# Row maxima copied from PSUM into the query stack, a softmax divided behind its value product, and two output projections in whole float32

**Profiler page.** One profiled execution on the slowest core, in us unless ns is written; L12 is line 12 of the kernel. 1 busy time (PEld: TensorE's weight loads), 2 busy tenths in 40 slices (PEclk: granted clock), 3 DMA queues, 4 the chain that ended last, 5 costly groups with the idle time before them and its releaser, 6 DMA issues.

```text
span 3991.3 us, 58259 instructions
## 1 busy us (share of the span) xinstructions
PE 3393.3 (85%) x19406; PEld 2516.8 (63%) x19406; DVE 2720.8 (68%) x8320; ACT 2003.3 (50%) x3683; POOL 1021.1 (26%) x1554
## 2 busy tenths in 40 slices
PE   2798888888888874789999999999999884799998
PEld 1566666666666652567777777777777653566665
DVE  5577777877877754356666667766666653588886
ACT  3355555555555542234444444444444443477776
POOL 1133433333433332112222222222222210000000
PEclk8899999999999986899999999999999976799999
DMA  6444444344444302134444444444444432000010
GB/s 180 68 84 85 74 77 80 76 91 80 75 76 79 63 16 74 32 74 70 84 86 86 85 86 85 84 82 84 82 84 86 75 70 85 1 32 32 32 32 22
DMA packets 207497, 284.23 MB, mean 71 GB/s; under 512 B 50977, under 2 KB 135970, under 8 KB 198370
## 3 DMA queue, kind: packets, MB, share of 16 engines
q1 hardware_dynamic: 207202, 280.52, 35.3%
HBM read 179.49 MB, written 96.73 MB: 69 GB/s over the span
## 4 chain that ended last, share of the span: by engine, by line
PE 63%; DMA 13%; DVE 9%; ACT 6%; issue 4%; POOL 3%; SPq 2%; POOLq 0%; ACTq 0%; DVEq 0%
PE ps L812 34%; DMA q_stack<-nmaxT 11%; PE ps L960 8%; PE ps L939 6%; PE ps L1158 5%; PE ps L974 4%; ACT pt L1623 2%; PE ps L914 2%; POOL pt L1812 1%; PE ps L985 1%; SPq L1937 1%; DVE ps L1304 1%; PE ps L1034 1%; DVE bn L1333 1%; DVE x_ring L1330 1%
## 5 line engine op out<-in xcount | busy, mean ns | idle before, releaser
L1304 DVE CUSTOM_DVE_ANT_0 ps<-ps,future 128x512 f32<-128x512 f32 (+3 forms) x2048 | 958.5, 514 | 335.4 <-PE ps L939 328.6
L1623 ACT ACTIVATE pt<-ps 128x512 f32<-128x512 f32 x1280 | 719.7, 597 | 513.4 <-PE ps L960 499.9
L960 PE MATMUL ps<-q_stack,k_stack 97*128 97x512 f32 (+3 forms) x2048 | 563.6, 355 | 214.7 <-DMA q_stack<-nmaxT 181.9
L1812 POOL TENSOR_SCALAR_AFFINE_SELECT pt<-pt 128x256 f32<-128x256 f32 x1024 | 404.9, 432 | 731.0 <-ACT pt L1623 730.8
L960 PEld LDWEIGHTS ps<-q_stack,k_stack 97*128 97x128 f32 x2048 | 365.7, 200 | 352.5 <-DMA q_stack<-nmaxT 214.2
L939 PE MATMUL ps<-k_stack,q_stack 96*128 96x512 f32 (+3 forms) x2048 | 540.0, 347 | 52.0 <-DVE nmax L1304 33.4
L939 PEld LDWEIGHTS ps<-k_stack,q_stack 96*128 96x128 f32 x2048 | 374.4, 203 | 130.4 <-issue 44.9
L974 PE MATMUL ps<-pt,v_ones 128*32 128x512 f32 (+3 forms) x4096 | 331.2, 468 | 34.0 <-POOL pt L1812 34.0
L1818 POOL TENSOR_TENSOR rs<-rs,mhalf 128x4 f32<-128x4 f32 x96 | 97.2, 1013 | 1024.7 <-DVE rs L1340 1024.7
L1834 POOL TENSOR_TENSOR hid<-hid,gate_of 128x512 f32<-128x512 f32 x128 | 164.3, 1283 | 690.4 <-DVE hid L1444 690.4
L812 PE MATMUL ps<-eh,w_hi 128*128 128x512 f32 (+1 forms) x672 | 282.1, 420 | 13.9 <-DVE xl L1285 11.4
(11 more groups left out here) (268 smaller groups left out, 7438.9 us busy)
## 6 DMA issues: line engine op xcount, KB each, us to landing
qk_scratch<-parts SPq DMA_DIRECT2D x64, 1024.0 KB, 5.5
q_stack<-qk_scratch SPq DMA_DIRECT2D x384, 128.0 KB, 5.0
k_stack<-qk_scratch SPq DMA_DIRECT2D x384, 128.0 KB, 5.7
gate_of<-gate_scratch SPq DMA_DIRECT2D x128, 256.0 KB, 5.0
x_mid<-x_ring SPq DMA_DIRECT2D x32, 512.0 KB, 2.6
x_ring<-x_mid SPq DMA_DIRECT2D x32, 512.0 KB, 4.9
x_ring<-in_x SPq DMA_DIRECT2D x16, 512.0 KB, 4.6
out_dram<-x_ring SPq DMA_DIRECT2D x16, 512.0 KB, 3.0
```

The costliest lines, as they stand in the source:

```text
L960: done = e.matmul(bank(bank_of[piece])[:, at:at + SEQ - j * P], a.k[0:97, base + h, j * P:(j + 1) * P], a.q[0:97, base + h, j * P:SEQ], st ...
L1304: done = e.tensor_tensor_reduce(src, src, future[:, SEQ - width:SEQ], -1.0, 3e38, ALU.add, ALU.min, nmax[:, g % 2, u // 5 * 2 + h, t:t + 1])
L1623: e.activation(dst, src, ACT.Exp).then_inc(exp_up.sem)
L1812: done = e.affine_select(out=blk, in_=blk, compare_op=ALU.is_ge, fill=0.0, base=0, pattern=[[0, 2], [1, P]], channel_multiplier=-1)
```

**Timings so far.**

| | us |
|---|---|
| time, median of 3 runs | 4009.02 (4006.51 to 4009.14) |
| the profiled execution: its time, its span | 3993.08, 3991.3 |
| TensorE busy | 3393.3 (85%) |
| VectorE busy | 2720.8 (68%) |
| ScalarE busy | 2003.3 (50%) |
| GpSimd busy | 1021.1 (26%) |
| stretch 140 to 1400 us (inside phase 1): PE / DVE / ACT / POOL busy | 1084.8 / 977.1 / 679.1 / 469.4 |
| stretch 1700 to 3200 us (inside phase 2): PE / DVE / ACT / POOL busy | 1381.8 / 1010.6 / 691.2 / 404.3 |

**Task.**

```python
def L0_attn(x, Wqkv, Wout, alpha, beta):            # 16 heads of 16
    q, k, v = (heads(a) for a in split(x @ Wqkv.T))
    logits = einsum('bhqd,bhkd->bhqk', q, k) * 0.25 + fourier_bias(alpha, beta)
    logits = where(causal, logits, -inf)
    return merge(softmax(logits) @ v) @ Wout.T

def L0_xattn(ctx, x, mask, wq, wk, wv, wo, ...):    # "cross0", 64 keys a batch, 16 heads
    logits = einsum('bhqd,bhkd->bhqk', heads(x @ wq_w + wq_b), heads(ctx @ wk_w + wk_b)) * 0.25
    attn = softmax(logits + mask * -1e9)
    return merge(attn @ heads(ctx @ wv_w + wv_b)) @ wo_w + wo_b
```

**Patch.**

- The maxima: `N` turns them in four transposes to 4 x 512 in PSUM, one row for each head. `mr` is no transfer any more: ScalarE copies these four rows into rows 96 to 99 of the query stack, once for each of the four heads, in two halves. In the key stack rows 96 to 99 of a head are ones in that head's own row and zeros in the others. `T` runs over 100 rows and waits for each half by itself.
- cross0: the exponentials aren't divided by their sums. A second matmul of the same probabilities with ones gives the sums in the layout of the product, and VectorE divides there. The reduction and reciprocal of VectorE and the multiplication of GpSimd in each `xe` go, as do the copies that split the product.
- The output projections of attention 0 and cross0 run in whole float32, from one operand instead of high and low parts; the bias of cross0 comes in by a matmul with a row of ones instead of an addition on GpSimd.
- The four multiplications of attention's `O` piece become one.
- The start times of nearly all pieces of phases 1 and 2 in `TABLE` are new, and with them the order on each engine (the numbers are left out below). The period of phase 1 is 75.14 instead of 74.24; that of phase 2 stays 91.43.

```diff
-    1: (74.24, {
+    1: (75.14, {
...
-            put("mr", n, g)
+            put("mr", n, g, 0)
+            put("mr", n, g, 1)
...
+            if kind == "N":
+                return max_row[key + (1,)], "scalar", ("mr",) + key + (1,)
...
-                 2 if kind in ("tc", "tm") else 1)
+                 2 if kind in ("tc", "tm", "xo") else 1)
...
+        def token_major_whole(e, i, x, w, bias):
+
+            for t in range(TT):
+                dst = bank(i + t // 2)[:, (t % 2) * DIM:(t % 2 + 1) * DIM]
+                ops = [(x[:, c, t * P:(t + 1) * P], w[:, c, :]) for c in range(CT)]
+                done = product(e, dst, ops if bias is None else ops + [(ones[:, :], bias[:, :])])
             return done
...
-                    e.transpose(bank(bank_of[piece])[0:GROUP * TT, 0:P], a.nmax[:, g % 2].rearrange("p h t -> p (h t)"),
-                                ident[:, :]).then_inc(nmax_up.sem)
+                    for t in range(TT):
+                        done = e.transpose(bank(bank_of[piece])[0:GROUP, t * P:(t + 1) * P], a.nmax[:, g % 2, :, t],
+                                           ident[:, :])
...
-                    if u == 0:
-                        e.wait_ge(*max_row[g % 2][n, g])
+                    if u % 5 == 0:
+                        e.wait_ge(*max_row[n, g, u // 5])
                     for free in left[piece]:
                         e.wait_ge(*free)
                     for h, j, at in TURNED[u % 5][0]:
                         done = e.matmul(bank(bank_of[piece])[:, at:at + SEQ - j * P],
-                                        a.k[0:97, base + h, j * P:(j + 1) * P], a.q[0:97, base + h, j * P:SEQ],
+                                        a.k[0:100, base + h, j * P:(j + 1) * P], a.q[0:100, base + h, j * P:SEQ],
                                         start=True, stop=True)
                     done.then_inc(t_up.sem)
...
-                    token_major(e, bank_of[piece], h, l, w).then_inc(tm_up.sem)
+                    if tag == "xw":
+                        done = token_major_whole(e, bank_of[piece], y, wx_out, xo_b)
+                    elif tag == "p0":
+                        done = token_major_whole(e, bank_of[piece], a.oh, w_out, None)
+                    elif tag == "p1":
+                        done = token_major(e, bank_of[piece], a.oh, a.ol, wo)
+                    else:
+                        done = token_major(e, bank_of[piece], a.xh, a.xl, wv[a.layer])
...
-                    e.wait_ge(*xe_up[key])
+                    e.wait_ge(*xe_exp[key])
...
-                        done = e.matmul(bank(bank_of[piece])[32 * p:32 * p + 32, :], vx[:, 4 * c + p, :], ptx[:, p, :],
+                        e.matmul(bank(bank_of[piece])[32 * p:32 * p + 32, :], vx[:, 4 * c + p, :], ptx[:, p, :],
+                                 start=True, stop=True)
+                    for p in range(4):
+                        done = e.matmul(bank(bank_of[piece] + 1)[32 * p:32 * p + 32, :], key_ones[:, :], ptx[:, p, :],
                                         start=True, stop=True)
...
-                    for t in range(TT):
-                        done = e.tensor_tensor(a.o[:, t, at:at + GROUP * HDIM].rearrange("p (g d) -> p g d", g=GROUP),
-                                               ov[:, t, :, 0:HDIM], a.rec[:, t, :, :].broadcast_to([P, GROUP, HDIM]),
-                                               ALU.mult)
-                    done.then_inc(o_up.sem)
+                    e.tensor_tensor(a.o[:, :, at:at + GROUP * HDIM].rearrange("p t (g d) -> p t g d", g=GROUP),
+                                    ov[:, :, :, 0:HDIM], a.rec[:, :, :, :].broadcast_to([P, TT, GROUP, HDIM]),
+                                    ALU.mult).then_inc(o_up.sem)
...
-                    e.tensor_reduce(mx[:, i, 0, :, :], sc[:, i, :, :], AX.X, ALU.max).then_inc(xs_max.sem)
-                elif kind == "xe":
-                    i = key[1] % 2
-                    e.wait_ge(*xe_exp[key])
-                    e.tensor_reduce(mx[:, i, 1, :, :], sc[:, i, :, :], AX.X, ALU.add).then_inc(mine.up())
-                    e.wait_ge(*mine.now)
-                    e.reciprocal(mx[:, i, 2, :, :], mx[:, i, 1, :, :]).then_inc(xe_rec.sem)
+                    e.tensor_reduce(mx[:, i, :, :], sc[:, i, :, :], AX.X, ALU.max).then_inc(xs_max.sem)
                 elif kind == "xo":
                     b, c = key
-                    e.wait_ge(*xo_hi[key])
-                    e.scalar_tensor_tensor(out=yl[:, c, :], in0=bank(bank_of[piece]), scalar=1.0,
-                                           in1=yh[:, c, :].bitcast(F32), op0=ALU.mult, op1=ALU.subtract).then_inc(xo_lo.sem)
+                    e.wait_ge(*xo_up[key])
+                    e.reciprocal(y_rec[:, :], bank(bank_of[piece] + 1)).then_inc(mine.up())
+                    if b and c == 0:
+                        e.wait_ge(*tm_up["xw", b - 1])
+                    e.wait_ge(*mine.now)
+                    e.tensor_tensor(y[:, c, :], bank(bank_of[piece]), y_rec[:, :], ALU.mult).then_inc(xo_y.sem)
 
                 elif kind == "gt":
...
-                elif kind == "N":
-                    n, g = key
-                    before = group_before(n, g, 1)
-                    if before:
-                        e.wait_ge(*max_row[1 - g % 2][before])
-                    e.wait_ge(*nmax_up[key])
-                    e.activation(att[n // BATCH].nmaxT[:, :], bank(bank_of[piece])[0:GROUP * TT, 0:P],
-                                 ACT.Copy).then_inc(nmax_copy.sem)
+                elif kind == "mr":
+                    n, g, half = key
+                    a = att[n // BATCH]
+                    base = (g % a.sets) * GROUP + 2 * half
+                    if half == 0:
+                        e.wait_ge(*nmax_up[n, g])
+                    for h in range(2):
+                        done = e.activation(a.q[96:100, base + h, :], bank(bank_of["N", n, g])[0:GROUP, :], ACT.Copy)
...
-                elif kind == "xo":
-                    b, c = key
-                    if c == 0:
-                        e.wait_ge(*xq_up[b, 1])
-                    e.wait_ge(*xo_up[key])
-                    e.activation(yh[:, c, :], bank(bank_of[piece]), ACT.Copy).then_inc(xo_hi.sem)
-
...
+                    for k in range(att[0].sets):
+                        done = e.tensor_copy(att[0].k[96:100, GROUP * k:GROUP * (k + 1), :],
+                                             ident[0:GROUP, 0:GROUP].unsqueeze(2).broadcast_to([GROUP, GROUP, SEQ]))
+                    done.then_inc(consts.sem)
...
-                elif kind == "xe":
-                    i = key[1] % 2
-                    e.wait_ge(*xe_rec[key])
-                    e.tensor_tensor(sc[:, i, :, :], sc[:, i, :, :], mx[:, i, 2, :, :].broadcast_to([P, HALF, CTX]),
-                                    ALU.mult).then_inc(xe_up.sem)
...
-                elif kind == "mr":
-                    n, g = key
-                    a = att[n // BATCH]
-                    base = (g % a.sets) * GROUP
-                    e.wait_ge(*nmax_copy[key])
-                    e.dma_start(a.q[96:97, base:base + GROUP, :].bitcast(F32).rearrange("p h (t q) -> p (h t) q", q=P),
-                                a.nmaxT[:, :].bitcast(F32)).then_inc(max_row[g % 2].sem, 16)
```

More of the change, by code:

```diff
@@ L56 @@
 W_PHASE = [
-    dict(qk=CT * 512, v=CT * 256, o=CT * 256, xq=CT * 256, xv=CT * 256, xo=CT * 256),
+    dict(qk=CT * 512, v=CT * 256, xq=CT * 256, xv=CT * 256),
     dict(w1=CT * 10 * HID, w3=CT * 10 * HID, w2=10 * DIM, router=CT * ROUTER,
@@ L127 @@
 TABLE = {
-    1: (74.24, {
+    1: (75.14, {
         "tensor": {
[21 rows of a table removed]
[23 rows of a table added]
         },
         "scalar": {
[16 rows of a table removed]
[16 rows of a table added]
         },
         "vector": {
[17 rows of a table removed]
[16 rows of a table added]
         },
         "gpsimd": {
[L190 to L195, removed]
+            "sel": [31.961, 39.342, 50.291, 53.533, 65.156, 67.05, 78.012, 81.235],
+            "ln a0": [101.922],
+            "xs": [124.165, 130.904, 132.274, 139.03, 145.057, 148.056, 159.51, 160.88],
+            "ln x0": [183.437],
         },
         "sync": {
[L198 to L203, removed]
+            "ld 1": [-103.086],
+            "send": [-36.37, -17.048],
+            "rows": [-27.621, -22.228, -8.202, 5.422],
+            "st 1": [194.284],
+            "kl": [85.531],
         },
@@ L207 @@
         "tensor": {
[25 rows of a table removed]
[25 rows of a table added]
         },
         "scalar": {
[19 rows of a table removed]
[19 rows of a table added]
         },
         "vector": {
[18 rows of a table removed]
[18 rows of a table added]
         },
         "gpsimd": {
-            "tb a1": [54.64],
-            "sel": [143.18, 148.25, 164.75, 172.21, 191.62, 196.65, 209.64, 216.88],
-            "ln a1": [269.21],
-            "h2": [None, None, -37.99, -29.93, -19.31, -11.84, 0.07, 7.56, 16.45, 22.74],
```

(155 more changed lines are left out.)

**Estimate beforehand.** TensorE was taken to set the pace in both changed phases, busy 3393 of 3991 us. From 4009 us, less 182 for transfer waits, plus 128 of new TensorE work, less 35 by clock: 3920 us, range 3845 to 4005.

**After the run.** Faster: a run takes 4.1% less time than it did.

The kernel after takes 3842.52 us (median of 4 runs, 3835.55 to 3843.78), against 4007.77 us (4005.38 to 4009.14, 4 runs) before. The ratio is 0.9585, 95% interval 0.9568 to 0.9601: 165 us faster.

The account below looks back on a forecast made before the run.

Parts of the forecast that it names:

- The new order I count as nothing.: Order of pieces on the engines in phases 1 and 2: the new start times were given no gain or loss.
- The lighter VectorE and GpSimd work of cross0: cross0 in phase 1: the work taken from these two engines was called mostly off the path, with no us in the sum.
- The 182 us of waits for the transfer: TensorE's idle time ended by the transfer of negated row maxima, 181.9 us over phases 1 and 2: nearly all to go.
- 128 us of new TensorE work: Added products, projections and transposes: 6.7 us a batch in phase 1 and 1.3 us in phase 2, over 16 batches.
- The doubled product: Summing probabilities by a matmul, phase 1: doubles a product of 1.00 us, twice a batch, 2.0 us a batch more.
- the transposes: Twelve further transposes of the row maxima a batch, at 0.44 us for four: 1.3 us a batch in each phase.
- The projection in whole float32 without bias: Attention 0's output projection, phase 1: 8 whole float32 products, 3.8 us, where split products took 3.03 us.
- The one with bias: cross0's output projection, phase 1: 12 whole float32 products, 5.6 us, where split products took 3.03 us.
- 35 us given back by the clock: Granted clock, 0.9 through both phases partly because of the transfer waits: with them gone, 35 us gained.
- Phase 1 to lose 30 us and phase 2 to gain 80: Net split by phase of waits removed against TensorE work added: phase 1 some 30 us longer, phase 2 some 80 shorter.
- The way to slower: ScalarE's copies, 2.4 us a group, hold a score bank; TensorE waits 1.5 us in 128 groups: 4145 us; slower 0.16.

**Why the prediction was wrong.**

The direction was right. The size was too small: 3920 us was named, with 3845 us as the lower bound, and 3842.5 us was measured, 165 us gained where 88 were expected. Two large terms were left out, and they have opposite signs.

**The main cause.** The gain comes from the transfer's going, worth 87 us by itself, and from the new order, worth 287 us to the kernel after, of which the new arithmetic of cross0 and the projections takes back 217. With only the transfer replaced by ScalarE's copies, in the old order, the kernel took 3912.4 us against 3999.7 us before in the same session. With all the new arithmetic in the old order it took 4129.8 us, and in the new order it takes 3842.5. (The three parts come to 157 us; the rest is the 8 us by which the kernel before differed between the sessions.) By phases, along the same path: phase 1 went 1544.6, 1494.7 with the copies, 1709.9 with the new cross0 and projections, 1514.8 us with the new order; phase 2 went 1806.4, 1775.6, 1782.0, 1687.5 us. The shares hold for this path only, as the parts aren't independent: with the transfer put back into the new order, beside the new cross0, the kernel took 4260 us, and phase 2, which has no cross0, was longer in it than before (1843.3 against 1806.4 us). The new order with the old cross0 wasn't run.

**"The new order I count as nothing."** This is the step that failed. The same instructions in the old order took 4129.8 us, 287 us more, slower than before the change. The order is not a matter of taste here, as each engine works off its list strictly. With SyncE and GpSimd alone in the old order, where pieces move by a few places only, GpSimd stood 15.50 us before a subtraction of cross0 while the masks behind it were wanted, and the kernel took 4084.8 us. The Trainium skill, "PSUM — Partial Sum Buffer", section "Engine vs sequencer instructions", calls the queues of ScalarE, VectorE and GpSimd strict FIFO; the trace agrees in this place.

**The lighter VectorE and GpSimd work of cross0, "mostly off the path".** The eight small reductions and reciprocals of a batch, and GpSimd's multiplication behind them, were indeed mostly off it: TensorE waited 25.3 us for that multiplication in phase 1, of it 1.2 us between 200 and 1300 us. What replaced them was not looked up, and this is the second step that failed: two reciprocals of 128x512 a batch, 3358 ns each, while a copy of the same shape takes 691 ns. VectorE isn't busier by it, 107.4 us in phase 1 against 112.9 us for what went (86.9 of reductions, 26.0 of reciprocals); the cost lies in the place. Each division holds two PSUM banks that the next products of TensorE want, and they waited 88.6 us for it in phase 1. With the reciprocal replaced by a copy (so without the division) phase 1 fell from 1514.8 to 1384.2 us and the period of a batch from 85.5 us to 77.2 (13 stores from 342.5 to 1269.2 us). In the old order it cost 169 us. The term was missing, and it worked against the gain. The Trainium skill, "VectorE: DVE Perf Modes", section "First, the fixed hardware budget", says that a reciprocal runs as an iterative divide with a repeat count of 8; the trace agrees that it is the dear one, at 4.9 times a copy.

**The 182 us of waits for the transfer.** They went entirely, and TensorE's idle time fell by 184 us. This looks like agreement but is luck, a sum of other things. With only the copies in the transfer's place it fell by 91 us, since 35.9 us of waits for the copies, 42.0 us for rows of the stacks and 26.8 us for `oT` came up behind. In the new order these are 4.3, 21.3 and 1.6 us, but 88.6 us for the division came in.

**128 us of new TensorE work.** The doubled product (32 us expected) is busy 34.1 us, and the transposes (21 us a phase) rose from 17.9 to 38.7 us in phase 1. The projection in whole float32 without bias, put at 3.8 us, takes 59.0 / 16 = 3.7 us without the reciprocal, and 79.1 / 16 = 4.9 us in the kernel after, behind its waits. The one with bias was put at 5.6 us and takes some 6.7 us in the one batch read in the timeline (1113.5 to 1120.2 us, at a granted clock of 1.00). The term was a little small: by the times at full clock it comes to some 144 us.

**35 us given back by the clock.** Mis-sized. The mean granted clock rose from 0.923 to 0.946, so the time at 1.2 GHz, the lower of the two levels, fell from an estimated 2 x 0.077 x 3991 = 615 us to 2 x 0.054 x 3842 = 415 us. The value product's 32 matmuls took 4.48 us at a granted clock of 0.51 and 2.40 us at 1.00, nearly twice the time, so by estimate about half of these 200 us, 100, was given back. This fits TensorE's busy time, which rose by 35 us and not by 128. Little of it fell where the waits for the transfer in phase 1 had been: between 200 and 1300 us the granted clock was 0.95 before and after.

**Phase 1 to lose 30 us and phase 2 to gain 80.** Phase 1 gained 30 and phase 2 119. In its steady state phase 1 came out even, 85.3 us a batch before and 85.5 after: TensorE is busy 4.6 us a batch more (881.3 to 936.9 us over 12 batches) and idle 4.4 us less, and among its waits the division took the place of the transfer (74.4 us for 62.6 between 200 and 1300 us).

**The way to slower**, ScalarE's copies holding a score bank, was real only in the old order, where scores waited 35.9 us for them in phase 1. In the new order it is 4.3 us. This fits TensorE's lists: scores stand directly behind the transposes of the maxima in 49 of the 64 groups of phase 1 in the old list, and in 18 in the new one. It was not tested by itself.

What stays open: which of the moved pieces bring the 94.5 us in phase 2. From the old order to the new, with the same instructions, TensorE's idle time there fell by 60.3 us and its busy time by 34.2 us. The waits for rows of the stacks went from 44.3 to 21.3 us, those for `oT` from 26.7 to 1.6, those for the hidden values of the experts (`hid_l`) from 23.5 to 6.3. Which lists did this was not tried one by one.

**What to carry to other kernels.**

Where every engine follows a fixed list, an arithmetic change and the order of the lists are one change: price it with the order laid anew, and compare against the old arithmetic in its own order, as new arithmetic in the old order, or the new order with the old transfer, can be slower than the start. Look up each instruction that comes in by its shape, not only those that go, and ask what it holds while it runs: here two long reciprocals a batch took no more of VectorE than the eight reductions and small reciprocals before, but each kept two PSUM banks from TensorE. And count a wait of TensorE at more than its length when the clock falls behind it.

**What the runs showed of the hardware that was not expected.**

- Taking 82.4 us of waits out of phase 1 shortened it by 130.6 us; the granted clock of the phase rose from 0.93 to 0.97, and TensorE's busy time on the same 8120 instructions fell by 51.2 us. A wait there cost about 1.6 times its length.
- VectorE's reciprocal of 128x512 float32 out of PSUM takes 3358 ns, the copy of the same 691 ns.
- ScalarE's copy of 4 partitions by 512 out of PSUM takes 574 ns, that of 128 by 512 had taken 591 ns before: few partitions made it hardly cheaper.
- In the steady state of phase 2 after the change the granted clock is 1.00 between 1820 and 3000 us, with TensorE busy 1151.7 of 1180 us; before, it was 0.98 between 1900 and 3100 us, with 1119.4 of 1200 us.
